# Splitting the expert activations: ScalarE also writes the rounded half of every first tile

**Profiler page.** The page is one execution under the profiler, slowest core; times in us unless marked ns, Lnnn a source line. Parts: engine busy times, 40 slices in busy tenths (PEclk is TensorE's granted clock), DMA queues, the critical chain, the costliest instruction groups (busy, mean ns, idle before and its releaser), DMA issues.

```text
span 1707.5 us, 33325 instructions
## 1 busy us (share of the span) xinstructions
PE 1629.8 (95%) x11699; PEld 1396.7 (82%) x11700; DVE 768.8 (45%) x1579; ACT 772.2 (45%) x1167; POOL 306.6 (18%) x310
## 2 busy tenths in 40 slices
PE   7999999999999999999999999966799999999975
PEld 6888888888888888888888888845699999999853
DVE  5224334243342442423424334244855556646597
ACT  3634535346354363453634535343534344343464
POOL 0001011011110111101101011012432222404144
PEclk9999999999999999999999999997899999999988
DMA  8546575564755745647456455453553345434353
GB/s 237 129 124 135 134 158 115 131 135 121 156 119 131 152 119 138 139 123 163 111 136 137 127 157 113 98 165 89 173 161 127 125 146 179 140 122 142 127 206 107
DMA packets 102271, 236.81 MB, mean 139 GB/s; under 512 B 28923, under 2 KB 31243, under 8 KB 102112
## 3 DMA queue, kind: packets, MB, share of 16 engines
q1 hardware_dynamic: 89408, 208.52, 45.9%
q0 software_dynamic: 12832, 27.88, 7.0%
HBM read 127.38 MB, written 22.05 MB: 88 GB/s over the span
## 4 chain that ended last, share of the span: by engine, by line
PE 90%; DVE 3%; DMA 2%; issue 2%; POOL 1%; SPq 1%; ACT 0%; DVEq 0%; POOLq 0%; ACTq 0%
PE ps_four L1129 16%; PE ps_four L1104 15%; PE ps_four L1402 12%; PE ps_scores L1164 11%; PE ps_scores L1425 11%; PE ps_four L1182 9%; PE ps_four L1147 5%; PE ps_four L1139 5%; PE ps_four L1193 1%; PE ps_four L1153 1%; DVE w_hl L754 1%; DVE hid_hl L1025 1%; PE ps_scores L1384 1%; PE ps_four L1352 1%; DMA xs_in<-xrows,tok_next 0%
## 5 line engine op out<-in xcount | busy, mean ns | idle before, releaser
L613 ACT ACTIVATE probs<-ps_scores 125x896 f32<-125x896 f32 x384 | 347.3, 919 | 144.7 <-PE ps_scores L1164 143.9
L1104 PE MATMUL ps_four<-ctx_hl,wk_hl 128*128 128x376 f32 x1488 | 300.2, 338 | 0.0
L1129 PE MATMUL ps_four<-wv_hl,ctx_hl 128*125 128x512 f32 x1152 | 272.5, 394 | 0.0
L1129 PEld LDWEIGHTS ps_four<-wv_hl,ctx_hl 128*125 128x125 f32 x1152 | 213.4, 185 | 52.5
L1104 PEld LDWEIGHTS ps_four<-ctx_hl,wk_hl 128*128 128x128 f32 x1488 | 247.0, 189 | 6.8 <-issue 5.4
L1164 PEld LDWEIGHTS ps_scores<-q_st,k_st 96*125 96x125 f32 x1536 | 204.0, 189 | 47.9 <-issue 34.0
L1164 PE MATMUL ps_scores<-q_st,k_st 96*125 96x224 f32 x1536 | 235.0, 281 | 5.9 <-DMA k_st<-kq_hl 4.8
L1402 PE MATMUL ps_four<-xs_hl,w_hl 128*128 128x448 f32 (+1 forms) x1032 | 212.7, 362 | 9.6 <-DVE xs_hl L754 9.6
L754 DVE TENSOR_TENSOR kq_hl<-ps_four,kq_hl 128x375 fp32r<-128x375 f32 x128 | 69.6, 548 | 336.2 <-ACT kq_hl L591 336.2
L754 DVE TENSOR_TENSOR w_hl<-w_raw,w_hl 128x1024 fp32r<-128x1024 f32 x128 | 171.1, 1378 | 100.1 <-ACT w_hl L685 99.5
L1402 PEld LDWEIGHTS ps_four<-xs_hl,w_hl 128*128 128x128 f32 x1032 | 191.3, 191 | 24.6 <-DVE xs_hl L754 8.9
(11 more groups left out here) (144 smaller groups left out, 1553.2 us busy)
## 6 DMA issues: line engine op xcount, KB each, us to landing
k_st<-kq_hl SPq DMA_DIRECT2D x768, 93.8 KB, 2.1
w_raw<-w SPq DMA_DIRECT2D x128, 512.0 KB, 4.4
q_st<-kq_hl SPq DMA_DIRECT2D x192, 112.0 KB
ctx_raw<-ctx_t SPq DMA_DIRECT2D x32, 375.0 KB, 4.6
x_in<-x SPq DMA_DIRECT2D x16, 448.0 KB, 3.9
x_res<-x SPq DMA_DIRECT2D x16, 448.0 KB, 4.3
xrows<-rows POOLq DMA_DIRECT2D x16, 448.0 KB, 3.6
out<-xn POOLq DMA_DIRECT2D x16, 448.0 KB, 9.3
```

The lines of the kernel that those rows point to most:

```text
L613: nc.scalar.activation(probs[0:SP, i % PB].rearrange("p (a h) l -> p a (h l)", a=2), ps_s[0:SP, i % 2, :, 0:2 * L], ACT.Sigmoid).then_inc( ...
L1104: last = mm(bank[:, 0:HALF + 1], w_hl["k"][:, a, k, g * P:(g + 1) * P], ctx_hl[:, c, k, h * (HALF - 1):h * (HALF - 1) + HALF + 1], start=( ...
L1129: last = mm(v_bank(b, t)[0:SP, :], ctx_hl[:, a, k, t * SP:(t + 1) * SP], w_hl["v"][:, c, k, :], start=(k == 0 and n == 0), stop=(k == KC - ...
```

**Old kernel.**

- profiled execution, time / span: 1709.21 / 1707.5 us
- TensorE busy, matmul / weight load: 1629.8 us (95%) / 1396.7 us (82%)
- VectorE / ScalarE / GpSimd busy: 768.8 (45%) / 772.2 (45%) / 306.6 us (18%)
- 1240 to 1600 us (experts 1 to 5), each 40 us: TensorE busy: 40.00
- 1640 to 1680 us (experts 6 and 7): TensorE / VectorE / ScalarE busy: 32.62 / 36.03 / 27.75 of 40 us
- TensorE's idle time before expert 7's token transposes (1648.70 us), and its releaser: 6.84 us, DMA xs_in<-xrows,tok_next
- GpSimd's additions res_b<-res,b_sb (L551) at 1203.18, 1644.02, 1683.09 us: 4.52, 4.60, 4.59 us

**Task.**

```python
x = x + cross_attention(layernorm(x), ctx, ctx)      # sigmoid scores, 16 heads
x = x + switch_ffn(layernorm(x))                     # 8 experts, top 1, capacity 448
# in an expert, with buf its routed tokens (capacity, 512):
h = gelu(einsum('ecd,edf->ecf', buf, W1) + b1)       # 2048 hidden features
expert_out = einsum('ecf,efd->ecd', h, W2) + b2
```

**Change tried.** For the first tile of each chunk (even f), ScalarE evaluates Gelu twice from the same PSUM tile: into the rounded operand, then into the full one. VectorE leaves out its cast for that tile and only subtracts. The second tile (odd f) is as before, its cast counted on a semaphore of its own.

```diff
@@ scalar: gelu(e, f), after its waits
+                if f % NF == 0:
+                    nc.scalar.activation(hid_hl[:, f % 4, 0, :], ps_h[:, f % 4, 0:CAP], ACT.Gelu,
+                                         bias=b1s[:, e, f:f + 1],
+                                         scale=STRETCH).then_inc(h_hi, 1)
                 nc.scalar.activation(hid[:, f % 4, :], ps_h[:, f % 4, 0:CAP], ACT.Gelu,
@@ vector: split_hidden(e, f)
                 dve.wait_ge(gelu_done, G0 + FT * e + f + 1)
-                if not (isinstance(e, int) and e == 0 and f < 4):
-
-                    dve.wait_ge(y_chunk, CH * e + f // 2 - 1)
-                v.tensor_copy(hid_hl[:, f % 4, 0, :], hid[:, f % 4, :]).then_inc(h_hi, 1)
-                dve.wait_ge(h_hi, FT * e + f + 1)
+                if f % NF:
+                    if not (isinstance(e, int) and e == 0 and f < 4):
+
+                        dve.wait_ge(y_chunk, CH * e + f // 2 - 1)
+                    v.tensor_copy(hid_hl[:, f % 4, 0, :], hid[:, f % 4, :]).then_inc(h_cast, 1)
+                    dve.wait_ge(h_cast, CH * e + f // NF + 1)
+                else:
+                    dve.wait_ge(h_hi, CH * e + f // NF + 1)
                 less(hid_hl[:, f % 4, 1, :], hid[:, f % 4, :], hid_hl[:, f % 4, 0, :]).then_inc(h_lo, 1)
```

More of the change, by code:

```diff
@@ L248, in whole @@
         w1_hi, w1_lo, w2_hi, w2_lo = sem("w1_hi"), sem("w1_lo"), sem("w2_hi"), sem("w2_lo")
-        h_out, gelu_done, h_hi, h_lo = sem("h_out"), sem("gelu_done"), sem("h_hi"), sem("h_lo")
+        h_out, gelu_done, h_hi, h_cast, h_lo = sem("h_out"), sem("gelu_done"), sem("h_hi"), sem("h_cast"), sem("h_lo")
         y_chunk, y_ready = sem("y_chunk"), sem("y_ready")
```

**Predicted.** The prediction took TensorE to bound experts 1 to 5 and VectorE's backlog the one-tile experts; 2.9 us each in experts 0 and 7 plus 0.5 us between 6 and 7 made 6.3 us, forecasting 1704.4 us, range 1700.5 to 1709.5.

**Effect.** The edit hardly moved the run time (-0.43%).

The changed kernel takes 1705.48 us, the median of 5 runs (1700.57 to 1707.29), beside 1711.42 us for the kernel before (5 runs, 1709.42 to 1713.16). The ratio is 0.9957, with a 95% interval of 0.9941 to 0.9972: faster by 0.43%, some 7 us, while the two medians are 5.9 us apart. The profiled execution took 1700.57 us, the quickest of the five, so its trace shows a little more gain (8.6 us of span) than the median.

What follows compares the result with a forecast made beforehand.

Steps and rivals of the forecast that it cites:

- nothing moves in experts 1 to 5: Experts 1 to 5: TensorE is busy without a gap, so trading a cast for a second activation moves nothing.
- VectorE remains the limit in the one-tile experts after losing a cast: Experts 0 and 7: VectorE falls from 4.28 to about 3.86 us a chunk, above 3.49; 2.9 us saved in each.
- ScalarE has just enough room: One-tile experts: a second activation of 0.63 us, with 0.44 us idle and slight overlaps, just about keeps TensorE's pace.
- 0.5 us more between experts 6 and 7: Between experts 6 and 7: TensorE waits 6.84 us for gathered tokens VectorE doesn't bring, so only 0.5 us is counted.
- The way to the other side: One-tile experts: ScalarE lacks room, 24 chunks stretch by 0.19 us each, giving 1715.2 us; slower by over 0.2% had chance 0.08.
- The milder failure: GpSimd's 4.6 us additions, beside which VectorE stands still, swallow the lead; no chance of its own given.

**Why the prediction was right, point by point.**

The main cause of the outcome is VectorE's work in the first and the last expert. Both take the one-tile branch, in which TensorE needs only 3.49 us a chunk, while VectorE needed about 4.2 us, fell behind, and had its backlog waited for at the end of the expert. In the kernel before TensorE's one-tile groups start 3.49 us apart, and VectorE's weight subtractions 4.20 us (the next one starts at 1195.67):

```profile
1191.47 2.35 DVE L754 TENSOR_TENSOR w_hl<-w_raw,w_hl 128x1024 fp32r<-128x1024 f32 x2
...
1192.85 1.94 PE L1371 MATMUL ps_four<-xs_one,w_raw 128*128 128x112 f32 x16
...
1196.34 1.93 PE L1371 MATMUL ps_four<-xs_one,w_raw 128*128 128x112 f32 x16
```

One cast a chunk less took 2.72 us from expert 0 (37.35 to 34.63 us) and 2.96 us from expert 7 (36.97 to 34.01 us). With the change made in those two experts alone the kernel took 1704.01 us beside 1711.29 for the kernel before on the same chip; with it made in the six others alone it took 1711.25.

- Step: nothing moves in experts 1 to 5, where TensorE is busy without a gap. Right. Experts 1 to 5 took 395.11 us before and 394.46 after, and 0.63 us of the 0.65 us is expert 1's first group of 24 matmuls: it took 7.18 us before, at a granted clock of 0.67 of full speed and after 7.49 us of idle time, and 6.55 us after the change, at 0.74 and after 4.93 us, so in part at the lower of the two clock levels in both. The rest of these experts took 387.93 and 387.91 us. The overall busy shares of 45% for VectorE and ScalarE said nothing about this; the share in the stage did (36 of 40 us for VectorE around 1660 us).
- Step: VectorE remains the limit in the one-tile experts after losing a cast, so the cast counts in full, 7 x 0.42 = 2.9 us in each of experts 0 and 7. Right: 2.72 and 2.96 us. The 0.42 us is the cast by starts (it lasts 0.39 us, and the subtraction behind it starts 0.42 us after it). The pace after was put at 3.86 us a chunk and measured 3.76 to 3.82, since the interval of 4.28 us it was taken from holds one cast of 0.47 us instead of 0.39; most other chunks of the kernel before are 4.19 or 4.20 us apart.
- Step: ScalarE has just enough room. Right: its period stayed 3.49 us, with 0.44 us idle before and none that the trace shows after (one interval in expert 0 became 3.83 us, with 0.27 us of waiting for weights in it). With the second activation added and every cast kept the kernel took 1710.99 us, with the cast dropped and no activation added 1704.82 us. So, within intervals of some 0.1 to 0.15% to either side, the addition is free and the removal is the whole gain; the stages say the same more finely, with 34.70 us for expert 0 and 34.01 us for expert 7 without the addition and 34.63 and 34.01 us with it. The two activations overlap: one starts 0.53 us after the other although each lasts 0.63 us, and counted by starts in this way the free room was 0.54 us a chunk. The Trainium skill (ScalarE: Activation LUTs, "What ACT_TABLE_LOAD costs") states 280 ns + 0.833 ns an element for such an instruction when its bias is a pointer, and an overlap of about 93 ns between neighbours; for 448 elements that is an estimate of 0.65 us, and this trace agrees, with 0.63 us and 0.10 us.
- Step: 0.5 us more between experts 6 and 7. Not borne out. The profiles of before and after differ by just that from expert 6's start to expert 7's first one-tile group (44.93 and 44.43 us), but 0.42 us of it lies in the last 24 matmuls (5.40 and 4.98 us from their start to the end of the stage), and up to their start the stage took 39.53 us before and 39.45 after, a difference of 0.08. The same stage took 44.67 to 47.04 us in the other four kernels, in no order that follows the change; in three of them TensorE ran those 24 matmuls in 6.50 to 6.56 us at a granted clock of 0.74. What TensorE waited for in this stage came mostly from DMA: gathered tokens (6.84 us before, 2.79 after) and weights (1.82 and 3.44 us). With the change in experts 1 to 6 alone no gain was measured (ratio 0.9998, 0.9986 to 1.0010, in which 0.5 us could hide). Of the forecast sum of 6.3 us, 5.7 us were thus shown. The medians differ by 5.9 us and the ratio by some 7, with an interval from about 5 to 10 us, so the whole time can't tell 6.3 from 5.7. The sum itself gives 1710.6 - 6.3 = 1704.3 us and not the 1704.4 us that were forecast.
- The way to the other side, ScalarE stretching each one-tile chunk by 0.19 us to 1715 us, did not happen. It charged the second activation with 0.63 us where it occupies 0.53, and put the room at 0.44 us, where it was 0.54 by starts.
- The milder failure, GpSimd's additions swallowing the lead, did not happen either. In expert 7 VectorE lost the same time to the addition in both kernels: a cast of 0.39 us took 4.69 us before (4.30 lost), and two subtractions of together 2.35 us took 6.66 us after (4.31 lost). The stall is moved, not lengthened, and VectorE is busy on either side of it. The cast in the kernel before:

```profile
1683.09 4.59 POOL L551 TENSOR_TENSOR res_b<-res,b_sb 112x2048 f32<-112x2048 f32 x1 [1.18 <-DMA res<-out,tok]
...
1683.24 4.69 DVE L1025 CAST hid_hl<-hid 128x448 fp32r<-128x448 f32 x1
```

**What to carry to other kernels.**

Ask for each stage how fast each helper repeats, not how busy it is over the whole: an engine at 45% overall was the limit in short stages, and in two of them relieving it paid. Here work moved for nothing onto an engine whose repeat time stayed at that of TensorE, 3.49 us; read the idle time within one period, and count both the room and the added instruction by the distance between starts. The same edit in six of the eight experts had no measurable worth, and it has used up ScalarE's 0.44 us a chunk in the one-tile branch, so a second tile moved in the same way, which was not tried, would ask for 0.53 us that are no longer there.

Ask too who reads what the limiting engine writes. By the code of the one-tile branch TensorE takes the whole activation and the raw weights for every output matmul, from chunk 0 on, and raw weights for the hidden tiles from chunk 1 on. The rounded halves and remainders of `hid_hl` are then read by no matmul in experts 0, 6 and 7: the cast whose removal gave the gain, and the subtraction behind it, feed nothing there. In those experts the cast could be dropped with nothing put in its place; the kernel that did so, and dropped it in the other five too, where it is needed, took 1704.82 us. To leave out these splits in the one-tile experts altogether, with no work moved to ScalarE, was not tried.

**What was not expected.**

VectorE's instructions stand still while GpSimd adds two tensors, and this happened once in each expert of the branch. Timeline of the changed kernel, in expert 0 and in expert 7:

```profile
1199.89 5.56 DVE L758 TENSOR_TENSOR hid_hl<-hid,hid_hl 128x448 fp32r<-128x448 f32 x1
1200.43 4.52 POOL L551 TENSOR_TENSOR res_b<-res,b_sb 112x2048 f32<-112x2048 f32 x1
...
1677.35 6.66 DVE L758 TENSOR_TENSOR w_hl<-w_raw,w_hl 128x1024 fp32r<-128x1024 f32 x2
...
1677.77 5.16 POOL L551 TENSOR_TENSOR res_b<-res,b_sb 112x2048 f32<-112x2048 f32 x1 [1.18 <-DMA res<-out,tok]
```

A subtraction of 0.62 us lasts 5.56 us beside it, more time lost at once than the change gives back in an expert. ScalarE goes on meanwhile (its activation at 1200.48 us takes 0.63 us). The Trainium skill (SBUF — State Buffer, "SBUF: two separate sides") says that the two engines share a pair of ports, that a VectorE instruction with two inputs in SBUF and a GpSimd instruction that reads SBUF exclude each other for a whole instruction, whichever starts first, and that ScalarE waits for neither. The trace agrees in the length of the stalls: in expert 7 the addition, begun 0.42 us after the first of VectorE's two subtractions, took 5.16 us instead of 4.52, and the two subtractions took 6.66 us instead of 2.35. It doesn't show the order: in expert 0 the subtraction is recorded as starting 0.54 us before the addition and still ends 0.50 us after it.

TensorE's clock differs between executions at the start of the experts, before the change can act. The first group of expert 0's matmuls follows 2.16 us of idle time in every kernel. It took 6.66 us in the kernel before and 5.09 us in the changed one. Of the four others, three took 6.66 or 6.67 us; the one with the cast dropped and nothing added, whose expert 0 begins as before the change, took 5.09 us. Busy time by window, of the kernel before, with the granted clock behind the engines:

```profile
1176.00:1180.00 4.00, 4.00 (x13) 3.63 (x14) 0.00 (x0) 0.00 (x0) 3.08 (x4) 0.59 0.20 55
```

The same window of the changed kernel:

```profile
1176.00:1180.00 4.00, 4.00 (x22) 3.71 (x21) 0.50 (x1) 1.16 (x2) 2.58 (x3) 1.00 0.21 55
```

Thirteen matmuls against twenty-two in the same 4 us: the granted clock was 0.59 of full speed, mostly the lower of its two levels, and 1.00. That is 1.57 us of the 8.6 us by which the two profiled spans differ, and no part of the change's gain. Why the clock rose sooner in one execution than in the other was not settled.
